# Product order, operand slots, the engine of the operand sums and the layout of four weights in a two-layer Strassen-Winograd kernel

## The diff under test

- The order of the seven products is P2, P1, P6, P7, P4, P5, P3 in place of P1, P6, P7, P4, P5, P3, P2. P2 and P1 now come first; PSUM accumulates as before.
- The split weights have three slots in place of two and the split moving operand four in place of three. The high and low part of the weights are made two steps ahead, not one.
- The sums S1, S2 and S3 of the weights and all sums of the moving operand are on VectorE. GpSimd keeps only the two halves of S4, now in place. In 18 of the 28 units the sums of the moving operand are formed over its own quadrants (T1, T4); in the units whose moving operand has to be kept (F1, UK) they are formed from the quadrants afresh, the sum for P4 by three operations and that for P6 by two.
- The four attention weights and the per-channel parameters are laid out by the host, so their 256 TensorE transposes, 32 ScalarE copies and 64 transfers (32 in, 32 out) leave the kernel.
- The softmax's scaling and the second batch element's gain move from VectorE to ScalarE. The spread of the second decay uses two matmuls for four.
- The loads of the next weights, the statistics and the softmax pieces are moved to the steps that the new order asks for.

Cut to its core:

```diff
-P1, P6, P7, P4, P5, P3, P2 = range(7)
+
+
+P2, P1, P6, P7, P4, P5, P3 = range(7)
 PRODUCTS = 7
 STEPS = 2 * PRODUCTS
 UNITS_F = 8
@@ -45,7 +47,10 @@
 A11, A21, A12, A22 = Q0, Q1, Q2, Q3
 B11, B12, B21, B22 = Q0, Q1, Q2, Q3
 
-LAST_P = {Q0: P4, Q1: P5, Q3: P3, Q2: P2}
+B_AT = {P2: B21, P1: B11, P4: B21, P5: B11, P3: B22}
+
+LAST_P = {Q0: P4, Q1: P5, Q3: P3, Q2: P1}
+FIRST = (P2, P6, P7, P4)
 
 RW, RF, RH, RC = range(4)
 A_AT = [(RW, RF, RH), (RH, RW, RC)] * (UNITS_F // 2) * B + [
@@ -59,8 +64,9 @@
 COLS = ["g_ssm", "b_ssm", "g_ffn", "b_ffn", "bb2", "gamma", "beta", "bq", "bk", "bv", "bd"]
 COL = {n: i * T for i, n in enumerate(COLS)}
 COL["bb1"] = len(COLS) * T
-NCOL = COL["bb1"] + HID // P
-PARAMS = len(COLS) + 1 + 2 + P // C
+C_WDT = COL["bb1"] + HID // P
+C_LOGA, C_BDT = C_WDT + 1, C_WDT + 2
+NCOL = C_BDT + 1
...
-SCAN_AT, SCAN_STEP = 4, 7
-NORM_AT = 60
-TOK_AT, TOK_STEP = 63, 3
-WT_STEPS = (1, 4, 8, 11)
+SCAN_AT, SCAN_STEP = 10, 7
+NORM_AT = 67
+TOK_AT, TOK_STEP = 71, 3
+
+SOFT_AT = (12, 13, 18, 19, 20, 20, 21, 22)
+A_SLOTS, B_SLOTS = 3, 4
 
 
...
+SUMS = [("S1_0", 0), ("S1_1", 1), ("S2_0", 1), ("S2_1", 2), ("S3_0", 3), ("S3_1", 4)]
 
 
 def sum_count(n, name):
-    return 12 * n + sums(n).index(name) + 1
+    return len(SUMS) * n + [s[0] for s in SUMS].index(name) + 1
+
+
+def in_place(n):
+
+    return KINDS[n] not in (F1, UK)
+
+
+def differences(n):
+
+    return (P6, P7) if in_place(n) else (P6, P7, P4, P5)
+
+
+def b_count(n, p, kh):
+    return sum(2 * len(differences(m)) for m in range(n)) + 2 * differences(n).index(p) + kh + 1
+
+
+def t_count(n, name):
+    return 4 * sum(in_place(m) for m in range(n)) + ["T1_0", "T1_1", "T4_0", "T4_1"].index(name) + 1
 
 
...
-        ring_hi = sb("ring_hi", [P, 2, 4, 2 * P], F32R)
-        ring_lo = sb("ring_lo", [P, 2, 4, 2 * P], F32R)
-        pb_hi = sb("pb_hi", [P, 3, 2, HALF], F32R)
+        ring_hi = sb("ring_hi", [P, A_SLOTS, 4, 2 * P], F32R)
+        ring_lo = sb("ring_lo", [P, A_SLOTS, 4, 2 * P], F32R)
+        pb_hi = sb("pb_hi", [P, B_SLOTS, 2, HALF], F32R)
         with ExitStack() as g:
-            pb_raw = sb("pb_raw", [P, 3, 2, HALF], F32, g)
-        pb_lo = sb("pb_lo", [P, 3, 2, HALF], F32R)
-        us = sb("us", [P, 4, HALF])
+            pb_raw = sb("pb_raw", [P, B_SLOTS, 2, HALF], F32, g)
...
@@ -281,7 +297,7 @@
             if k in (F1, UK, UV, UD):
                 eng.wait_ge(in_w[q], 16 * w_loads(n))
             elif k == F2:
-                eng.wait_ge(gelu_done, 8 * (n // 2) + {Q0: 2, Q1: 4, Q3: 6, Q2: 8}[q])
+                eng.wait_ge(gelu_done, 8 * (n // 2) + {Q2: 2, Q0: 4, Q1: 6, Q3: 8}[q])
             elif k == UQ:
                 eng.wait_ge(xa, T * (x_use(n) + 1))
...
+            link(nc.gpsimd.memset(sel[:], 0.0))
+            for q in range(4):
+                ins = nc.gpsimd.affine_select(out=sel[:], in_=sel[:], compare_op=ALU.not_equal, fill=1.0,
...
+            def s4(n, h):
+
+                pool.wait_ge(a_sum, sum_count(n, f"S3_{h}"))
+                pool.wait_ge(a_lo, step(n, 2 * P6 + h) + 1)
+                ready_a(pool, n, A12)
                 x = a_half(n, A11, h)
-                nc.gpsimd.tensor_tensor(x, a_half(n, A21, h), x, ALU.subtract).then_inc(a_sum, 1)
-
-            def v_free(n, p, h):
-                if n:
-                    pool.wait_ge(a_lo, step(n, 2 * p + h) + 1)
...
-                    first_u(n, 0)
-                    first_u(n, 1)
-                    second_u(n, 0)
-                    second_u(n, 1)
-                    s1(n, 0)
-                    s1(n, 1)
-                s2(n, 0)
-                s2(n, 1)
-                s3(n, 0)
-                s3(n, 1)
                 s4(n, 0)
                 s4(n, 1)
...
-            def weight_hooks(gs):
-                for w in range(4 * T):
-                    if gs == step(UNITS_F + w // 4, WT_STEPS[w % 4]):
-                        pe.wait_ge(wn_in[w % 2], 16 * (w // 2 + 1))
-                        if w:
-                            pe.wait_ge(w_ev, w)
-                        transposes(tp[1], lambda t: wnat[:, w % 2, t * P:(t + 1) * P]).then_inc(w_tp, 1)
+                        transposes(tp[0], lambda t: xnat[:, 0, t * P:(t + 1) * P]).then_inc(z_tp, 1)
 
             def group_hooks(gs):
                 for b in range(B):
...
-                    w_hi, w_lo = ring_hi[:, gs % 2, k, :], ring_lo[:, gs % 2, k, :]
-                    m_hi, m_lo = pb_hi[:, r % 3, k % 2, :], pb_lo[:, r % 3, k % 2, :]
+                    w_hi, w_lo = ring_hi[:, gs % A_SLOTS, k, :], ring_lo[:, gs % A_SLOTS, k, :]
+                    m_hi, m_lo = pb_hi[:, r % B_SLOTS, k % 2, :], pb_lo[:, r % B_SLOTS, k % 2, :]
...
                     src = a_half(n, A12, h)
-                nc.scalar.activation(ring_hi[:, gs % 2], src, ACT.Copy).then_inc(a_hi, 1)
+                nc.scalar.activation(ring_hi[:, gs % A_SLOTS], src, ACT.Copy).then_inc(a_hi, 1)
 
             def b_high(n, p, kh):
 
                 r = piece(n, p, kh)
-                if p in (P7, P4, P5):
-                    act.wait_ge(b_sum, 6 * n + 2 * (p - P7) + kh + 1)
-                    src = pb_raw[:, r % 3]
-                elif p == P6:
-                    slot_free(act, r)
-                    act.wait_ge(a_sum, sum_count(n, f"Ub{kh}"))
-                    src = us[:, 2 * kh:2 * kh + 2, :]
+                if p in differences(n):
+                    act.wait_ge(b_sum, b_count(n, p, kh))
+                    src = pb_raw[:, r % B_SLOTS]
                 else:
                     slot_free(act, r)
-                    q = {P1: B11, P3: B22, P2: B21}[p]
-                    ready_b(act, n, q, kh)
-                    src = b_half(n, q, kh)
-                nc.scalar.activation(pb_hi[:, r % 3], src, ACT.Copy).then_inc(b_hi, 1)
+                    if p == P5:
...
+                for t in range(T):
+                    if gs == SCAN_AT + SCAN_STEP * t + 1:
+                        act.wait_ge(xn1_in, 16 * (t + 1))
+                        nc.scalar.activation(xnat[:, 0, :], xnat[:, 0, :], ACT.Identity, bias=col("b_ssm", t),
+                                             scale=col("g_ssm", t)).then_inc(gain_rdy, 1)
                 if gs == NORM_AT:
                     root(NORM2 + 1, 3)
...
-                    if gs == step(UNITS_F * (b + 1), 9):
+                    if gs == step(UNITS_F * (b + 1), 8):
                         root(GNORM + b, 4 + b)
-                    for i, at in enumerate((10, 11, 12, 13, 15, 16, 17, 18)):
...
+                            nc.scalar.activation(x, x, ACT.Copy, scale=smx[:, 3, t:t + 1]).then_inc(att_rdy, 1)
 
             a_high(0)
+            a_high(1)
             act.wait_ge(z_ev, 3 * T)
-            b_high(0, P1, 0)
-            b_high(0, P1, 1)
+            b_high(0, P2, 0)
+            b_high(0, P2, 1)
             for gs in range(STEPS * NU):
-                if gs + 1 < STEPS * NU:
-                    a_high(gs + 1)
+                if gs + 2 < STEPS * NU:
+                    a_high(gs + 2)
                 if gs:
                     evict(gs - 1)
...
                 n, s = divmod(gs, STEPS)
                 p, h = divmod(s, 2)
-                if p in (P7, P3):
+                if p == P7:
                     src = vs[:]
                 else:
-                    src = a_half(n, {P1: A11, P6: A11, P4: A22, P5: A21, P2: A12}[p], h)
+                    src = a_half(n, {P2: A12, P1: A11, P6: A11, P4: A22, P5: A21, P3: A11}[p], h)
                 dve.wait_ge(a_hi, gs + 1)
-                low(ring_lo[:, gs % 2], src, ring_hi[:, gs % 2]).then_inc(a_lo, 1)
+                low(ring_lo[:, gs % A_SLOTS], src, ring_hi[:, gs % A_SLOTS]).then_inc(a_lo, 1)
+
+            def s1(n, h):
+                ready_a(dve, n, A21)
+                ready_a(dve, n, A22)
+                x = a_half(n, A21, h)
+                nc.vector.tensor_tensor(x, x, a_half(n, A22, h), ALU.add).then_inc(a_sum, 1)
+
+            def s2(n, h):
+
+                dve.wait_ge(a_sum, sum_count(n, f"S1_{h}"))
+                dve.wait_ge(a_lo, step(n, 2 * P1 + h) + 1)
+                x = a_half(n, A11, h)
+                nc.vector.tensor_tensor(x, a_half(n, A21, h), x, ALU.subtract).then_inc(a_sum, 1)
+
+            def s3(n, h):
+                dve.wait_ge(a_sum, sum_count(n, f"S2_{h}"))
+                if h:
+                    dve.wait_ge(a_lo, step(n, 2 * P7) + 1)
+                elif n:
+                    dve.wait_ge(a_lo, step(n - 1, 2 * P7 + 1) + 1)
+                nc.vector.tensor_tensor(vs[:], a_half(n, A22, h), a_half(n, A11, h), ALU.subtract).then_inc(a_sum, 1)
+
+            def sums(gs):
+                n, s = divmod(gs, STEPS)
+                if s == 0:
+                    s1(n, 0)
+                    t1(n, 0)
+                if s == 1:
+                    s1(n, 1)
+                    s2(n, 0)
+                    t1(n, 1)
+                if s == 2:
+                    s2(n, 1)
+                if s == 3:
+                    s3(n, 0)
```

(127 more changed lines are left out.)

289 lines of the change are left out of this document (109 added, 180 removed).

## The program it belongs to

```python
# layer 0: state-space block and FFN, per batch element of 1024 tokens x 1024 features
xn = _ln(x, g_ssm, b_ssm)
dt = softplus(einsum('bsrc,c->bsr', xn, w_dt) + b_dt)
cs = cumsum(dt * -exp(log_A), axis=1)
M = where(tmask, exp(cs[:, :, None, :] - cs[:, None, :, :]), 0.0)
ssm_out = einsum('btjr,bjrc->btrc', M, xn) + x
fn = _ln(ssm_out, g_ffn, b_ffn).reshape(b, s, d * d)
h = gelu(fn @ W1 + bb1, approximate=False)          # W1 1024 x 4096
x = ssm_out + (h @ W2 + bb2).reshape(b, s, d, d)    # W2 4096 x 1024
# layer 1: attention over channels, c = 1024, h*w = 1024
std = group_norm(x, gamma, beta)
values, keys, queries = (conv1x1(std, W, b) for W, b in ((Wv, bv), (Wk, bk), (Wq, bq)))
attention = softmax(matmul(queries, keys) * c ** -0.5, axis=2).transpose(0, 2, 1)
x = x + conv1x1(matmul(attention, values), Wd, bd)
```

## Where the time went without the edit

| | before |
|---|---|
| time, median of 3 | 2565.09 us (2564.9 to 2568.96) |
| the profiled execution: its time, its span | 2567.48 us, 2565.4 us |
| PE busy | 2354.7 us, 92% of the span, 10393 instructions |
| DVE busy | 2095.7 us, 82%, 1633 instructions |
| ACT busy | 1184.6 us, 46%, 1258 instructions |
| POOL busy | 1012.0 us, 39%, 351 instructions |
| chain that ended last, by engine | PE 53%, DVE 30%, issue 8%, ACT 6%, POOL 2% |
| PE idle from 240 to 2500 us, by what ended it | DVE reg_h L1271 34.5 us, DVE reg_c L1271 32.0, issue 23.6, DVE ring_lo L1209 19.8, DVE pb_lo L1209 9.0 |
| DMA | 220.92 MB, mean 86 GB/s |

### One profiled run, no edit

How to read it: one execution, slowest core, us unless ns; L and a number is a source line. 1 busy time by engine, 2 the same in 40 slices (tenths; PEclk the granted TensorE clock), 3 DMA queues, 4 the chain that set the end, 5 groups by cost and what they waited for, 6 DMA issues and landing times.

```text
span 2565.4 us, 26543 instructions
## 1 busy us (share of the span) xinstructions
PE 2354.7 (92%) x10393; PEld 1900.8 (74%) x10393; DVE 2095.7 (82%) x1633; ACT 1184.6 (46%) x1258; POOL 1012.0 (39%) x351
## 2 busy tenths in 40 slices
PE   4968999999999989999999998998799999988999
PEld 3756777777787768887878876777677777776777
DVE  6578988988878988788788888887788879876886
ACT  3544344355455454554545554345444453455432
POOL 0053344425433543354344543253154344531541
PEclk8789999999999999999999999999999999998999
DMA  3302222213322443323423541012013220110111
GB/s 141 131 17 91 67 75 97 93 52 108 118 69 104 166 154 99 99 82 115 125 92 89 173 161 69 1 66 66 0 66 131 99 99 1 66 66 1 66 66 66
DMA packets 134618, 220.92 MB, mean 86 GB/s; under 512 B 5608, under 2 KB 63072, under 8 KB 134496
## 3 DMA queue, kind: packets, MB, share of 16 engines
q1 hardware_dynamic: 133984, 219.17, 25.3%
q10 hardware_dynamic: 512, 0.06, 0.0%
HBM read 173.08 MB, written 46.14 MB: 85 GB/s over the span
## 4 chain that ended last, share of the span: by engine, by line
PE 53%; DVE 30%; issue 8%; ACT 6%; POOL 2%; DMA 1%; SPq 0%; ACTq 0%; POOLq 0%; DVEq 0%
PE ps L769 48%; DVE ring_lo L1209 9%; DVE pb_lo L1209 6%; DVE pb_raw L1233 5%; DVE reg_c L1271 3%; ACT ring_hi L897 3%; PE tp L637 2%; ACT pb_hi L914 2%; PE ps L655 1%; DVE reg_h L1271 1%; DVE smx L1348 1%; POOL reg_h L583 1%; DVE reg_c L1310 1%; PE ps L664 1%; POOL reg_h L589 1%
## 5 line engine op out<-in xcount | busy, mean ns | idle before, releaser
L769 PE MATMUL ps<-pb_hi,ring_hi 128*128 128x512 f32 x3136 | 997.9, 400 | 160.6 <-DVE reg_h L1271 36.1
L769 PE MATMUL ps<-pb_lo,ring_hi 128*128 128x512 f32 x3136 | 981.7, 395 | 0.0
L769 PE MATMUL ps<-pb_hi,ring_lo 128*128 128x512 f32 x3136 | 979.0, 394 | 0.0
L769 PEld LDWEIGHTS ps<-pb_hi,ring_hi 128*128 128x128 f32 x3136 | 580.9, 191 | 330.2 <-issue 197.4
L769 PEld LDWEIGHTS ps<-pb_hi,ring_lo 128*128 128x128 f32 x3136 | 597.8, 191 | 128.6
L769 PEld LDWEIGHTS ps<-pb_lo,ring_hi 128*128 128x128 f32 x3136 | 597.0, 190 | 128.4
L914 ACT ACTIVATE pb_hi<-pb_raw 128x1024 fp32r<-128x1024 f32 x168 | 178.2, 1061 | 466.8 <-DVE pb_raw L1233 466.8
L1209 DVE TENSOR_TENSOR pb_lo<-pb_raw,pb_hi 128x1024 fp32r<-128x1024 f32 x168 | 240.2, 1430 | 148.7 <-ACT pb_hi L914 148.7
L1209 DVE TENSOR_TENSOR ring_lo<-reg_w,ring_hi 128x1024 fp32r<-128x1024 f32 x160 | 280.4, 1753 | 89.1 <-ACT ring_hi L897 89.0
L607 POOL TENSOR_TENSOR vs<-reg_w 128x1024 f32<-128x1024 f32 x32 | 90.6, 2830 | 476.8 <-DVE ring_lo L1209 476.8
L897 ACT ACTIVATE ring_hi<-reg_w 128x1024 fp32r<-128x1024 f32 x160 | 168.8, 1055 | 225.4 <-PE ps L769 219.3
(11 more groups left out here) (181 smaller groups left out, 2508.0 us busy)
## 6 DMA issues: line engine op xcount, KB each, us to landing
reg_w<-in_L_conv_W SPq DMA_DIRECT2D x64, 1024.0 KB, 5.7
reg_w<-wt_scratch SPq DMA_DIRECT2D x24, 1024.0 KB, 5.2
wt_scratch<-wnat SPq DMA_DIRECT2D x32, 512.0 KB, 6.6
reg_f<-x_scratch SPq DMA_DIRECT2D x24, 512.0 KB, 6.8
x_scratch<-reg_c SPq DMA_DIRECT2D x16, 512.0 KB, 5.8
reg_c<-x_scratch SPq DMA_DIRECT2D x16, 512.0 KB, 8.3
reg_c<-in_x SPq DMA_DIRECT2D x8, 512.0 KB, 7.2
reg_w<-in_x SPq DMA_DIRECT2D x8, 512.0 KB, 8.4
```

The lines of the kernel that those rows point to most:

```text
L769: last = nc.tensor.matmul(ps[h][:, e * HALF:(e + 1) * HALF], w[:, e * P:(e + 1) * P], m, start=p in (P1, P5, P2) and k == 0 and i == 0, st ...
```

## Measured

The edit saved 3.3% of the run time.

The changed kernel takes 2482.38 us (median, 2481.84 to 2482.57) against 2565.93 us before (2564.9 to 2568.96): a ratio of 0.9672, with a 95% interval of 0.9655 to 0.9689, or 83.6 us less. The profiled execution spans 2480.5 us.

The account below looks back on a forecast made before the run. The prediction took TensorE to bound the main loop. From 2565 us it took 55 for transposes, 10 for the start and 50 for slots, and added 15 for clustered VectorE work: 2465 us, range 2405 to 2540 us.

Parts of the forecast that it names:

- 30 us off VectorE's busy time: On VectorE over the run: scalings moved to ScalarE take 30 us off its busy time.
- Transposes leave TensorE: In the main loop: 256 weight transposes at 0.215 us each leave TensorE, saving about 55 us, nearly all where it is full.
- The start of the loop: At the loop's start: no longer waiting for GpSimd sums behind one another saves some 10 us.
- VectorE's account: VectorE over the run: 345 us of sums gained, about 357 us relieved, 30 us of scalings lost; about 2054 us, as before.
- Slots against the pile of sums: In the loop: extra weight and moving slots win 50 us of idle time; clustered VectorE operations in second-FFN-product units cost 15 us.
- The other side: Whole kernel: VectorE, in program order, becomes the bottleneck without relief, 2640 us; chance of slower by over 0.2%: 0.11.
- the relief: On VectorE: fewer GpSimd sums beside it remove about 357 us of slowdown, 1.27 us for each GpSimd sum.

## Afterwards

### Why the forecast total held and its parts did not

The forecast was 2465 us, from four gains and one loss; measured were 2482.4 us, within the range of 2405 to 2540 us. The total is near by luck: a gain that was missed and others that were overrated cancelled.

A unit is one of the 28 matrix products, 14 steps of 5.44 us where nothing disturbs it, numbered from 0. F1 and F2 are the FFN's two products, UK, UQ, US and UV the attention's keys, queries, scores and values; the softmax works on the result of US, beside the end of US and the start of UV.

**The main cause was not in the forecast.** More than half of the 83.6 us comes from taking the softmax's pieces apart. With that part alone in the old kernel the time fell by 45.8 us; with that part alone undone in the new kernel it rose by 45.4 us. The part is two edits in one, the later steps and the scaling on ScalarE, and they were not tried apart. The forecast had booked only the scaling, as part of 30 us off VectorE's busy time, and looked no further. It saw TensorE idle for 68 us from 1600 to 2480 us and meant to win such time back by more slots; the softmax alone gave its 45.8 us with the old number of slots. What cost the time was not busy time but a round trip in both directions within one step: VectorE's maximum, ScalarE's exponential, the weights' high part queued behind it, their low part on VectorE, then the eviction that TensorE waits for. In the old kernel the steps there took up to 10.1 us for 5.44, with no engine full, and TensorE's granted clock fell to 0.80. In the old trace it could be read from the waits over 240 to 2500 us, ScalarE's exponential waiting for VectorE (total us, times, longest):

```profile
ACT reg_h L1008 <- DVE smx L1350: 38.8, 8, 8.6
ACT reg_c L1008 <- DVE smx L1350: 38.7, 8, 8.6
```

**Transposes leave TensorE: forecast 55 us, measured 18.2 us** with the host-laid weights alone. The size was wrong twice. The 0.215 us for a transpose was taken from a stretch at the start (60 to 120 us), in which the granted clock was 0.65; in the loop a slab of eight lengthens a step from 5.44 to 6.35 us, 0.114 us each, 29 us in all. And 11 of those 29 us did not come back, because those steps waited for something else as well. In the changed kernel even the 18 us are not to be seen in the middle of the run: F1 units are at 79.8 us as before, F2 units at 85.2 for 84.0. The transposes were not put back into the changed kernel, so what their leaving is worth there stays open.

**The start of the loop: forecast 10 us.** The direction and the size were right for what it named, the GpSimd sums in a row of about 3 us each, on which the second product waited. Steps 0 to 2 of unit 0 took 28.2 us before and 18.0 us after. With the old number of slots in the changed kernel they took 19.5 us and with the weights' sums S1 to S3 back on GpSimd 18.1 us; so it is the moving operand's sums, by their engine or by the order that asks for them later, and these two were not tried apart. In the profiled executions the loop also began 4.6 us earlier. The rest of the 21.5 us that unit 0 lost is partly only moved: beginning the second batch element's scan later, alone in the old kernel, took 8.7 us off unit 0 and 3.5 us off the run.

**VectorE's account: forecast about 2054 us busy, measured 2025.3 us.** That step was right. Each GpSimd sum that left relieved VectorE by about what a sum costs it: 284 more sums at 1.218 us, and low parts down from 1.753 to 1.218 us. The other way the price is higher: with 168 sums of the weights back on GpSimd VectorE was busy 89 us longer than in the changed kernel (2114.6 us), though it did 168 sums fewer. In the new trace two sums of the fifth step of a UV unit show why; VectorE's instruction (DVE) ends 1.09 us after GpSimd's (POOL), as if it had begun only then. Start, us, engine, line:

```profile
1777.43 2.41 POOL L570 TENSOR_TENSOR reg_w<-reg_w 128x1024 f32<-128x1024 f32 x1 [70.59 <-DVE vs L1167]
```

```profile
1777.27 1.22 DVE L1270 TENSOR_TENSOR reg_h<-ps,reg_h 128x1024 f32<-128x1024 f32 x1
1778.41 2.52 DVE L1210 TENSOR_TENSOR pb_raw<-reg_f 128x1024 f32<-128x1024 f32 x1
```

The eviction beside the same GpSimd sum, which has one input in PSUM, keeps its 1.22 us. The Trainium skill, "SBUF — State Buffer", section "Who interferes with whom", states this as a rule: a VectorE instruction with two inputs in SBUF contends with a GpSimd instruction that reads SBUF, one with at most one input there does not unless it runs in a mode that uses both ports, and whichever comes second is blocked for the whole of the other. The trace agrees for both instructions shown.

**A gain that the forecast did not name: small operations beside GpSimd sums.** The first UK unit fell from 97.8 to 88.1 us. In the old kernel its step 10 took 17.11 us, with one wait of TensorE of 11.5 us. There VectorE computes the group norm's scale in a chain of operations on 128x8 elements, and GpSimd works on sums without a pause. Six of these small operations took 13.1 us together. Two of them, and the GpSimd sums beside them (start, us, engine, line):

```profile
1594.11 2.31 DVE L1063 TENSOR_TENSOR st<-st 128x8 f32<-128x8 f32 x1
1596.46 2.28 DVE L1064 TENSOR_SCALAR st<-st 128x8 f32<-128x8 f32 x1
```

```profile
1590.65 5.75 POOL L571 TENSOR_TENSOR us<-reg_c 128x1024 f32<-128x1024 f32 x2
1596.35 4.65 POOL L577 TENSOR_TENSOR us<-reg_c,us 128x1024 f32<-128x1024 f32 x2
```

The same two in the changed kernel, which has no GpSimd sum there:

```profile
1561.81 0.17 DVE L995 TENSOR_TENSOR st<-st 128x8 f32<-128x8 f32 x1
1562.01 0.17 DVE L996 TENSOR_SCALAR st<-st 128x8 f32<-128x8 f32 x1
```

Each of the six took about as long as one GpSimd sum, the second one shown also, though it has one input and not two. Step 10 is down to 5.44 us; part of the 11.7 us goes again in step 7, which grew from 5.46 to 11.4 us. The 17.11 us stand in all three kernels that had one part of the change alone, and with S1 to S3 back on GpSimd UK stayed at 87.5 us and these operations at 0.17 us: what freed them is that the sums of the moving operand left GpSimd, or stand elsewhere.

**Slots against the pile of sums: forecast 50 us gained by riding over late pieces and 15 us lost to sums clustered at the start of a unit, 35 us net.** Both effects are there, and the net had the wrong sign: outside unit 0, the softmax and the transposes, the units of the loop together became about 5 us longer, not 35 us shorter (the loop lost 80.3 us, of which 46.5 with the softmax alone, 17.3 with the weights alone and 21.5 in unit 0; that these add up is assumed). With slots and look-ahead put back the changed kernel took 2589.9 us, 107.6 us more. But they mostly carry what the change itself piles up: VectorE has up to six large operations, 7.3 us, in a step of 5.44 us. In the steady FFN units, where neither softmax nor start plays a part, the changed kernel takes 79.8 and 85.2 us; the old kernel with host-laid weights takes 77.0 and 81.9. So slots, product order and new sums together lose about 3 us a unit there. The amount of VectorE's work is not the reason: in unit 11 it is busy 67.3 us, against 74.9 us in the old kernel with host-laid weights. TensorE's waits in the changed kernel over 150 to 2460 us, and below them those of the old kernel over 150 to 2540 us, say the same: the waits for evictions have mostly gone, those for operand parts have grown.

```profile
PE ps L708 <- DVE pb_lo L1136: 60.1, 52, 2.2
PE ps L708 <- issue: 33.2, 24, 2.2
PE ps L708 <- ACT ring_hi L826: 19.9, 19, 1.4
PE ps L708 <- DVE reg_c L1270: 13.9, 9, 4.0
```

```profile
PE ps L769 <- DVE reg_h L1271: 36.1, 12, 11.5
PE ps L769 <- DVE reg_c L1271: 32.0, 26, 6.0
PE ps L769 <- issue: 30.5, 28, 4.4
PE ps L769 <- DVE ring_lo L1209: 26.5, 9, 6.7
PE ps L769 <- DVE pb_lo L1209: 10.8, 16, 1.8
```

Putting the sums S1 to S3 back on GpSimd doesn't mend the pile: it took 63.1 us more than the changed kernel, as the products that need them then wait for GpSimd.

**The sum as measured.** 45.8 us from the softmax and 18.2 us from the weights, each alone, leave 19.6 us of the 83.6 for all the rest: the loop's earlier start (4.6 us), unit 0 (21.5 us), the first UK unit (some 7 us beyond both single parts) and the two UV units (9.4 us beyond them), less about 3 us in each of the six steady FFN units and some 5 us elsewhere. Nothing here prices the product order by itself, nor the extra slots in the old kernel.

**The other side.** The feared case, VectorE as the bottleneck because the relief does not come (2640 us), did not happen, since the relief came in full. What came nearest to it was the changed kernel without the extra slots, 2589.9 us with the same VectorE busy time (2026.3 us): not the amount of VectorE's work but its place in the unit decides.

### What to carry to other kernels

Look for stretches in which no engine is full and price the round trips there first: a hand-over from one in-order engine to another and back within one step costs both engines' queues, and setting each leg a step later, with one leg moved to the other engine, was worth 46 us here. Take a duration only from a stretch with the granted clock of the place where it is to be used, and count work on a full engine as saved only where the step does not wait for something else as well. Moving sums from GpSimd to VectorE was free in busy time, because each had held VectorE up for about as long as it takes there, but here it paid only with slots and look-ahead enough for the steps into which the sums are piled. Keep chains of small VectorE operations away from a row of GpSimd sums: six of them took 13.1 us here, at 0.17 us each without the sums.

### What was not expected of the hardware

In the steps stretched by the softmax, where TensorE was idle for up to 6 us at a time, the mean granted clock was 0.80 and 0.92, so part of them was run at the lower of the two levels, 1.2 GHz and not 2.4; in the same windows it was 1.00 once the pieces stood apart. How much of the 45.8 us is clock and how much waiting was not separated. A step of 24 matmuls of 128x512 takes 5.44 us, 0.227 us each, in all the kernels here, and eight 128x128 transposes in its midst add 0.91 us.
